# The first attention of a transformer kernel, recast as matmuls over groups of eight tokens

## The edit

The scores of eight tokens and their 16 heads become one 128x128 matmul. Each query and context tile (a unit) is split into bf16 parts high, mid and low; six combinations of them, 96 rows, are turned by TensorE and copied into stacks for queries and keys. Behind these stand 25 rows with large values that take the pairs of different tokens, and those above the diagonal, out of the softmax. The stacks are double: one of four sections of four tiles is in use while the next is prepared. A round takes four such groups, 512 score columns: TensorE computes the scores, VectorE the row maxima; the negated maxima, in two bf16 parts, are turned every four rounds; five rounds behind, TensorE computes the scores again with keys in rows and adds the maxima; ScalarE exponentiates; seven rounds behind, TensorE weighs the values, which are taken out of the key stack by a matmul, with a column of ones for the sum. The results are turned back, divided and added to x by VectorE. There are 64 rounds, all written out; the first eight units are split ahead of them, the other 24 between them. The quantising of the feed-forward weights moves to GpSimd in eight chunks (their scales are computed by VectorE in one piece), and turning these weights moves into the last rounds. The loads come in another order, and the mask rows are written by DMA.

```diff
-        QR = 4
-        NB = H // QR
-        PAIRS = [QR * QR * b * (b + 1) // 2 for b in range(NB + 1)]
...
+        NS, NC = 4, 4
+        ST = P * NC
+        NJ = P // 8
+        NBLK = NS * NJ
+        NMAC = NBLK // 4
+        NU = NS * 4
+        ROWS = 6 * HD + 8 + H + 1
+        S2_LAG, PV_LAG = 5, 7
+        C = zT[:].rearrange("p k n -> p (k n)").rearrange("p (t d) -> p t d", t=T)
+        zflat = zT[:].rearrange("p k n -> p (k n)")
+        qst, kst = [[arena[:, (2 * o + par) * H * ST // 2:(2 * o + par + 1) * H * ST // 2].bitcast(BF16)
+                     .rearrange("p (c n) -> p c n", c=NC) for par in range(2)] for o in range(2)]
+        a0 = 2 * H * ST
...
+        part_buf = [wspace[:, 768 * k:768 * k + 768].bitcast(BF16).rearrange("p (h a d) -> p h a d", h=H, a=6)
+                    for k in range(4)]
+        rest_buf = [wspace[:, 3072 + D * k:3072 + D * k + D].rearrange("p (h d) -> p h d", h=H) for k in range(4)]
+        zq = [wspace[:, 4096 + D * k:4096 + D * k + D] for k in range(2)]
...
+        prob = [sig[:, k, :] for k in range(4)]
+        mask_src = [work[P - QB:P, 1024 * o:1024 * o + 1024].bitcast(BF16) for o in range(2)]
+        val = [work[:, 2048 + 512 * k:2560 + 512 * k].rearrange("p (g v) -> p g v", v=QB) for k in range(2)]
+        out_t = [pt_more[:].rearrange("p a b c -> p (a b c)"), zflat[:, 0:4 * ST]]
...
+        def group(buf, c, j):
+            return buf[0:ROWS, c, P * j:P * j + P]
+        def split(u):
+            return u // 8, u // 2 % 4, u % 2
+        FIRST_UNITS = 8
...
+        QPOS = {"high": (0, 3, 2), "mid": (3, 2, 2), "low": (1, 1, 1)}
+        KPOS = {"high": (1, 3, 1), "mid": (0, 2, 5), "low": (4, 1, 1)}
...
+        UNIT_AT = {NJ * (u // 8 - 1) + (5, 6, 7, 9, 10, 11, 13, 14)[u % 8]: u for u in range(FIRST_UNITS, 8 * NS)}
+        Z_AT = {i - 4: u for i, u in UNIT_AT.items() if u % 2}
+        H_AT = {i - 3: u for i, u in UNIT_AT.items() if u % 2}
+        L_AT = {i - 1: u for i, u in UNIT_AT.items() if u % 2}
+        BACK_AT = {NJ * (sn + 2) + qq: (sn, qq) for sn in range(NS - 1) for qq in range(4)}
+        BN_AT = {NJ * (sn + 2) + 4 + k: NC * sn + k for sn in range(NS - 2) for k in range(NC)}
+        WEIGHTS_AT = {i: n for n, i in enumerate([i for i in range(NJ * 3, NBLK + 1) if i % 4 != 3])}
...
@@ gpsimd @@
+            def weight_chunk(k):
+                if k == 0:
+                    pool.wait_ge(scale_set, 1)
+                chunk = raw[:, GC * k:GC * k + GC, :]
+                each = [v[:, GC * k:GC * k + GC].unsqueeze(2).broadcast_to((P, GC, QB)) for v in (winv, wscale)]
+                wq.mark(pool.tensor_tensor(chunk, chunk, each[0], ALU.mult))
+                wq.wait()
+                wq.mark(pool.tensor_scalar(chunk, chunk, MAGIC, 1.0, ALU.add, ALU.mult))
+                wq.wait()
+                wq.mark(pool.tensor_scalar(chunk, chunk, -MAGIC, 1.0, ALU.add, ALU.mult))
+                wq.wait()
+                pool.tensor_tensor(chunk, chunk, each[1], ALU.mult).then_inc(w_ready, 1)
+            ks = Count(pool, k_step)
+            def key_parts0(u):
+                sn, k, _ = split(u)
+                if k == 0:
+                    pool.wait_ge(c_in[sn], 16)
+                pool.wait_ge(turn_done, 2 * (u - 3))
+                src, rest_ = C[:, NC * sn + k, :].rearrange("p (h d) -> p h d", h=H), rest_buf[u % 4]
+                ks.mark(pool.tensor_copy(part(u, "high"), wide(src, 3)))
+                ks.wait()
+                ks.mark(pool.tensor_tensor(rest_, src, part(u, "high")[:, :, 0, :], ALU.subtract))
+                ks.wait()
+                ks.mark(pool.tensor_copy(part(u, "mid"), wide(rest_, 2)))
+                ks.wait()
+                pool.tensor_tensor(part(u, "low")[:, :, 0, :], rest_, part(u, "mid")[:, :, 0, :], ALU.subtract)\
+                    .then_inc(k_ready, 1)
+            def query_mid(u):
+                pool.wait_ge(r_ready, nth(u) + 1)
+                pool.tensor_copy(part(u, "mid"), wide(rest_buf[u % 4], 2)).then_inc(m2_ready, 1)
+            for u in range(FIRST_UNITS, 8 * NS):
+                if u % 2 == 0:
+                    key_parts0(u)
+                else:
+                    query_mid(u)
+                    if u // 2 - 4 < 8:
+                        weight_chunk(u // 2 - 4)
...
@@ sync @@
+            def load_quarter(q):
+                sp.dma_start(C[:, 4 * q:4 * q + 4, :], ctx_dram[:, 4 * q:4 * q + 4, :]).then_inc(c_in[q], 16)
                 sp.dma_start(X[:, 4 * q:4 * q + 4, :], x_dram[:, 4 * q:4 * q + 4, :]).then_inc(x_in[q], 16)
-                sp.dma_start(C[:, 4 * q:4 * q + 4, :], ctx_dram[:, 4 * q:4 * q + 4, :]).then_inc(c_in[q], 16)
+            load_quarter(0)
+            load_quarter(1)
             sp.dma_start(rawg, A["L0_ffn_w_gate"].rearrange("(f p) i -> p f i", p=P)).then_inc(w_in, 16)
             sp.dma_start(rawu, A["L0_ffn_w_up"].rearrange("(f p) i -> p f i", p=P)).then_inc(w_in, 16)
             sp.dma_start(rawd, A["L0_ffn_w_down"].rearrange("(o p) i -> p o i", p=P)).then_inc(w_in, 16)
+            load_quarter(2)
+            load_quarter(3)
+            sp.wait_ge(mask_ready, 2)
+            for par in range(2):
+                for o in range(2):
+                    sp.dma_start((qst, kst)[o][par][6 * HD:ROWS],
+                                 mask_src[o][0:ROWS - 6 * HD].unsqueeze(1).broadcast_to((ROWS - 6 * HD, NC, H * P)))\
+                      .then_inc(mask_in, 16)
...
@@ scalar @@
+            def z_of(u):
+                sn, k, _ = split(u)
+                t = NC * sn + k
+                if k == 0:
+                    act.wait_ge(shift_ready, min(sn + 1, 2))
+                if u >= 4:
+                    act.wait_ge(r_ready, nth(u - 4) + 1)
+                act.activation(zq[k % 2], X[:, t, :], ACT.Identity, bias=shift[:, t:t + 1], scale=rstd[:, t:t + 1])\
+                   .then_inc(zq_ready, 1)
+            def high0(u):
+                sn, k, o = split(u)
+                if u >= 4:
+                    act.wait_ge(turn_done, 2 * (u - 3))
+                if o:
+                    act.wait_ge(zq_ready, u // 2 + 1)
+                elif k == 0:
+                    act.wait_ge(c_in[sn], 16)
+                src = zq[k % 2] if o else C[:, NC * sn + k, :]
+                act.copy(part(u, "high"), wide(src.rearrange("p (h d) -> p h d", h=H), 3)).then_inc(h_ready, 1)
+            def mid0(u):
+                act.wait_ge(r_ready, u + 1)
+                act.copy(part(u, "mid"), wide(rest_buf[u % 4], 2)).then_inc(m_ready, 1)
+            def take_half0(u):
+                sn = u // 8
+                act.wait_ge(turn_done, 2 * u + 1)
+                wait(act, a_second, NJ * (sn - 1))
+                wait(act, v_done, 4 * (sn - 1))
+                act.copy(half_stack(u, 0), half_psum(u, 0)).then_inc(half0_ready, 1)
+            def exp(b):
+                act.wait_ge(a_second, b + 1)
+                wait(act, a_weighed, b - 3)
+                act.activation(prob[b % 4], PS[:, 2 + b % 2, :], ACT.Exp, scale=float(HD) ** -0.5).then_inc(a_exp, 1)
+            def take_values(m):
+                act.wait_ge(v_done, m + 1)
+                wait(act, a_weighed, 4 * (m - 1))
+                act.copy(val[m % 2].rearrange("p g v -> p (g v)"), PS[:, 6, :]).then_inc(v_ready, 1)
+            def take_out(m):
+                act.wait_ge(a_weighed, 4 * m + 4)
+                wait(act, back_done, 4 * (m // 4 - 1))
+                act.copy(out_t[m // 4 % 2][:, ST * (m % 4):ST * (m % 4) + ST], PS[:, 4 + m % 2, :])\
+                   .then_inc(out_ready, 1)
             def copy_weights(n):
                 act.wait_ge(wt_done, n + 1)
+                act.copy(weight_group(n), PS[:, 6, :]).then_inc(wt_copied, 1)
+            for u in range(FIRST_UNITS + 1):
+                if u < FIRST_UNITS:
+                    if u % 2:
+                        z_of(u)
+                    high0(u)
+                if u >= 1:
+                    mid0(u - 1)
+                if u == 0:
+                    act.wait_ge(pat_ready, 1)
+                    act.copy(mask_src[1].rearrange("p (r n) -> p r n", r=H), mask_pat[P - QB:P, 1]
+                             .rearrange("p t h -> p (t h)").unsqueeze(1).broadcast_to((QB, H, P))).then_inc(mask_ready, 1)
+                if u >= 2:
+                    take_half0(u - 2)
+            take_half0(FIRST_UNITS - 1)
+            first_deviation(2, 4, T)
+            for i in range(NBLK + PV_LAG + 2):
+                if 0 <= i - S2_LAG < NBLK:
+                    exp(i - S2_LAG)
+                if i % 4 == 3 and i < NBLK:
+                    take_values(i // 4)
+                if i in UNIT_AT:
+                    take_half0(UNIT_AT[i])
+                if i % 4 == 3 and i >= 11:
+                    take_out(i // 4 - 2)
+                if i in Z_AT:
+                    z_of(Z_AT[i])
+                if i in H_AT:
+                    high0(H_AT[i])
+                if i in WEIGHTS_AT:
```

(274 more changed lines are left out.)

283 lines of the change are left out of this document (68 added, 215 removed).

## What the kernel has to compute

```python
x = x + L0_xattn(layernorm(x), ctx, ctx)      # the part that changes
x = x + L0_ffn(layernorm(x), ...)             # 4-bit weights, 16-bit activations
x = x + L1_xattn(layernorm(x), ctx, ctx, ...) # 16 heads over 256 positions
x = x + L1_ffn(layernorm(x), ...)             # 8 experts, one for each token

def L0_xattn(q, k, v):                 # NHEADS = 16, hd = 16
    qh = q.reshape(B, S, 16, 16); kh, vh likewise
    scores = einsum('bsqd,bskd->bsqk', qh, kh) / sqrt(16)   # among the 16 heads of one token
    scores = where(tril(ones(16, 16)), scores, -1e18)
    return einsum('bsqk,bskd->bsqd', softmax(scores), vh).reshape(B, S, 256)
```

## The kernel as it stood

| what | before |
|---|---|
| median of 3 runs | 902.53 us (901.86 to 902.84) |
| the profiled execution, its own time | 907.02 us |
| span of the profiled execution | 905.2 us |
| mean granted clock of TensorE | 0.892 |
| busy in the span: PE, PEld | 710.5 us (78%), 517.2 us (57%) |
| busy in the span: DVE, ACT, POOL | 596.8 us (66%), 322.1 us (36%), 296.5 us (33%) |
| instructions | 13,370 |

### One profiled run, no edit

The page is one execution under the profiler, slowest core; times in us unless marked ns, Lnnn a source line. Parts: engine busy times, 40 slices in busy tenths (PEclk is TensorE's granted clock), DMA queues, the critical chain, the costliest instruction groups (busy, mean ns, idle before and its releaser), DMA issues.

```text
span 905.2 us, 13370 instructions
## 1 busy us (share of the span) xinstructions
PE 710.5 (78%) x4102; PEld 517.2 (57%) x4103; DVE 596.8 (66%) x1145; ACT 322.1 (36%) x556; POOL 296.5 (33%) x269
## 2 busy tenths in 40 slices
PE   3999999997799830009967989988998796379996
PEld 3788887876344310008755767766676473247674
DVE  7799999989533993784535776686677642523332
ACT  1211111114545884213333654655654532012221
POOL 3576667763001993950001001001001000034442
PEclk9999999998899975558977999999999975579998
DMA  9200000000000000000092000000000024022320
GB/s 309 63 1 0 0 0 0 0 0 1 0 0 0 0 1 0 0 0 0 1 351 67 13 2 13 12 0 12 0 0 23 16 102 163 23 74 87 98 85 18
DMA packets 24255, 34.76 MB, mean 38 GB/s; under 512 B 2014, under 2 KB 19680, under 8 KB 23968
## 3 DMA queue, kind: packets, MB, share of 16 engines
q1 hardware_dynamic: 21280, 26.23, 8.6%
q0 software_dynamic: 2944, 8.13, 3.0%
HBM read 27.80 MB, written 7.47 MB: 39 GB/s over the span
## 4 chain that ended last, share of the span: by engine, by line
PE 47%; DVE 30%; issue 11%; POOL 5%; ACT 4%; DMA 2%; DVEq 1%; SPq 0%; POOLq 0%; ACTq 0%
DVE arena L1038 7%; PE PS L1633 7%; PE PS L1654 5%; PE PS L1859 5%; PE PS L1874 4%; PE PS L1775 4%; PE PS L1693 3%; DVE negm L1346 3%; PE PS L1578 3%; PE PS L1761 2%; PE PS L1749 2%; PE PS L1763 2%; DVE arena L212 2%; PE PS L1723 2%; POOL sig L534 1%
## 5 line engine op out<-in xcount | busy, mean ns | idle before, releaser
L1578 PE MATMUL PS<-arena,ident 128*128 128x160 f32 x512 | 141.5, 447 | 0.0
L1578 PEld LDWEIGHTS PS<-arena,ident 128*128 128x128 f32 x512 | 106.2, 211 | 29.4
L1654 PE MATMUL PS<-wspace,work 128*128 128x256 f32 x192 | 44.3, 396 | 80.4 <-DVE work L1247 80.4
L1346 DVE TENSOR_REDUCE negm<-PS 128x2 f32<-128x512 f32 x128 | 86.6, 685 | 14.9 <-PE PS L1749 14.4
L1633 PE MATMUL PS<-zT,wspace 128*128 (+1 forms) x192 | 87.5, 608 | 8.2 <-ACT arena L789 4.2
L1038 DVE TENSOR_TENSOR arena<-z,arena 128x256 f32<-128x256 f32 (+1 forms) x64 | 90.6, 1475 | 0.7 <-ACT z L714 0.7
L1654 PEld LDWEIGHTS PS<-wspace,work 128*128 128x128 f32 x192 | 38.3, 200 | 86.9 <-DVE work L1247 81.2
L212 POOL TENSOR_TENSOR arena<-small,arena 128x768 f32<-128x768 f32 (+1 forms) x32 | 72.5, 2286 | 3.5 <-POOL small L500 3.4
L576 POOL CAST zT<-wspace 128x1536 bf16<-128x1536 f32 x7 | 10.3, 1467 | 188.5 <-DVE wspace L1293 188.5
L1633 PEld LDWEIGHTS PS<-zT,wspace 128*128 128x128 f32 x192 | 36.0, 193 | 59.1 <-issue 41.8
L1761 PE MATMUL PS<-arena 96*128 96x256 bf16 x256 | 66.6, 285 | 2.3 <-ACT sig L892 1.8
(11 more groups left out here) (238 smaller groups left out, 1455.0 us busy)
## 6 DMA issues: line engine op xcount, KB each, us to landing
arena<-in_L_ffn_W_dram SPq DMA_DIRECT2D x2, 4096.0 KB, 21.2
X<-in_x_dram SPq DMA_DIRECT2D x4, 512.0 KB, 8.5
arena<-in_ctx_dram SPq DMA_DIRECT2D x4, 512.0 KB, 9.4
rows_zx<-X SPq DMA_DIRECT2D x4, 512.0 KB, 3.7
rows_zx<-zT SPq DMA_DIRECT2D x4, 512.0 KB, 3.0
arena<-in_L_ffn_b_dram SPq DMA_DIRECT2D x1, 2048.0 KB, 6.9
sig<-in_ctx_dram SPq DMA_DIRECT2D x4, 256.0 KB, 2.8
work<-in_ctx_dram SPq DMA_DIRECT2D x4, 256.0 KB, 2.8
```

The source lines that it names most:

```text
L1346: dve.tensor_reduce(negm[:, :, h], s_bank[h % 2], AX.X, ALU.max, negate=True).then_inc(max_done, 1)
L1578: ins = pe.matmul(PS[:, par, 0:PAIRS[NB]], ident[:], prod[par][:, :, d], start=False, stop=(d == HD - 1))
L1654: ins = pe.matmul(PS[:, 6 + par, 0:D], ok[par][:, f, :], downT[:, f, :], start=(f == 0), stop=(f == KF - 1))
```

## Timing with the edit

The edit cost 8.6% of the run time.

The changed kernel takes 980.8 us (median of 4, 974.79 to 985.36) against 902.68 us (median of 4): 1.0862 times the time before, 95% interval 1.0795 to 1.0929. It was forecast faster, at 886 us, and is 78 us slower.

A forecast was written before the change was run, and what follows sets the result against it. TensorE was to bound the loop at 143 us, VectorE and ScalarE close behind; with about 50 us before and 15 after, the stage ends near 206 instead of 218.6 us. With some overlap about 16 us saved: 886 us, between 864 and 908.

The forecast's parts named there:

- the price of a matmul: Loop of the first attention, TensorE: a 128-column bf16 matmul costs 0.074 us, so a round's twelve score matmuls take 0.89 us.
- the clock of the old fp32 stage: First attention before the change: TensorE busy 60.0 us from 60 to 120 us, with the clock at 1.00.
- The rival named ahead: Loop rounds: four engines hand over in order; at 2.5 us a round, stage ends at 225, kernel 909 us; slower: 0.18.
- The maximum that VectorE takes each round: Loop, VectorE: 0.685 us a round, within an estimated 1.6 to 1.7 us a round with its other work.
- ScalarE's copy of half a turned tile into its stack: Loop, ScalarE: 1.0 us for each half stack, within an estimated 1.6 to 1.7 us a round with its other work.
- Removing the products: First attention: the change takes away the products, GpSimd's weighting and the fp32 adding matmuls; VectorE was busy 59.99 of 60 us.
- 50 us to the first scores: Before the loop: eight units split first, then VectorE's twelve statistics and a reduction of 4,608 weights, so about 50 us.
- 143 us of rounds: Loop, TensorE: 64 rounds 102 us, 384 transposes 28, turning back and weights 13: 143 us, 2.2 us a round.
- 15 us of drain: End of the first attention's stage, after the rounds: drain and turning back take 15 us.

## Review

### Why the prediction was wrong: the second scores change their row count at every matmul, and the clock stayed low for most of the loop

- **The cause.** The changed kernel took 980.8 us against 902.68. Its second scores are pairs of bf16 matmuls of 128 columns: the product of keys and queries over 121 rows, and a matmul over 48 rows that adds the negated row maxima. With these 48 rows filled up with zeros to 96, and the computation the same, the kernel took 898.46 us against 904.34 for the kernel before, 0.9919 times (0.9885 to 0.9953). The loss thus comes from matmuls of 121 and of 48 rows taking turns, 512 in all. At the full clock each starts 0.16 us after the last, against 0.06 us when neighbours have 121 and 96 rows. With every second pair turned round, which leaves four changes of the row count a round instead of eight, the kernel took 925.4 us, and only the matmuls at a change were late.
- **What the skill says of it.** The Trainium skill, "TensorEngine Tiling (Array Packing)", section Tiling Modes, states that changing the tiling mode drains TensorE, and lists tilings of 64 and of 128 rows. If 48 rows run in the first and 121 and 96 in the second, this is that drain; no run shows in which tiling a matmul ran. The traces agree in where the 0.10 us is lost, and it is they that give the price.
- **The step that failed: the price of a matmul.** The prediction priced all twelve score matmuls of a round, four for the first scores and eight for the second, at 0.074 us each, from 128-column transposes of the second attention, which run eight at a time, all alike, in a stage that ran at a clock of 0.97. In the loop the second scores cost 0.16 us each at the full clock and 0.22 us at the low one. The loop of 64 rounds took 228 us (first scores at 55.71 us, end of the last weighing at 283.7), 3.6 us a round, where 2.2 were forecast.
- **What was left out: the clock.** The prediction names the clock of the old fp32 stage, 1.00, and prices the new loop as if it kept it. The new loop got 0.56, 0.59 and 0.50 between 60 and 215 us although TensorE was busy for 149.3 of these 155 us. A round (weighing, first and second scores) takes 2.77 us at the low clock (135.36 to 138.13 us) and 1.87 at the full one (249.07 to 250.94). The 16 transposes that prepare one query or context tile take 1.87 and 1.02 us (at 141.20 and 223.58 us on the chain). In that stretch 39 rounds and 21 preparations pass, 88% of the time at the low clock: (39 x 0.90 + 21 x 0.85) x 0.88 = 47 us at most, an estimate from these rows. The change of rows alone, at the full clock, is 512 x 0.10 = 51 us. The two make 98 us. With 96 rows not all of it comes back: TensorE is then idle for 25.2 us between 60 and 205 us, where it was idle for 5.7 between 60 and 215 us, and the clock there is 0.94 and not 1.00. That leaves less than 79 us, and the stage measured 75.0 us shorter (291.14 to 216.16 us).
- **The cause of the low clock.** This is shown in part. The changed kernel and its three variants enter the loop alike, at 0.50 to 0.52 between 50 and 60 us, where TensorE mostly waits. With 96 rows the clock is 1.00 between 80 and 90 us; in the changed kernel it is 0.63 there, and 0.56 and 0.59 from 60 to 120 and from 120 to 180 us. With half of the changes gone it was, in the same two stretches, 0.87 and 0.89, with none left 0.89 and 0.97, and with 128 matmuls of 512 columns added for nothing 0.77 to 0.94, at no cost in time (977.12 us). So it was higher in each run that left the array less to wait for or gave it more to stream. The changes alone do not keep it down: from 222 to 282 us they go on at 1.00, with fp32 matmuls where the transposes had been, and what raised the clock there was not tested. The Trainium skill, "TensorE: Matmul & The Clock Gate", Part 1, says that the throttled clock is the default and that activity releases it. These runs agree; they add that a TensorE that the profile calls 96% busy can still be held at 1.2 GHz. How the two causes share the 80 us was worked out, not measured apart.
- **The rival named ahead had the sign and the wrong reason.** It was that four engines hand each round to each other, at 2.5 us a round and 909 us. In the changed kernel TensorE was idle for 5.7 of 155 us: it hardly waited for anybody. Hand-offs came out only with the maxima over 96 rows, where TensorE was idle for 25.1 us of 120.
- **What held.** The maximum that VectorE takes each round (0.684 us, forecast 0.685) and ScalarE's copy of half a turned tile into its stack (1.008 against 1.0) came as priced; VectorE's copy of the other half took 1.22 us where the second attention's copy takes 0.68, off the path. Removing the products freed VectorE and GpSimd as said. The forecast's terms, 50 us to the first scores, 143 us of rounds and 15 us of drain, add up to 208 us and not 206. With 96 rows they measured 57.9, 151 and 7 us: the stage ends at 216.16 us (before: 218.56). The mended kernel gains about 6 us, not 16, and most of it lies behind the stage (680.8 us to the end of the span instead of 686.6): the late start and the hand-offs took most of what the stage should have saved.

### What to carry to other kernels

Before pricing a matmul from another stage, look at its neighbours: when matmuls of few rows take turns with matmuls of many, fill the few up with zero rows (here 96 beside 121 was free and 48 beside 121 was not; where between them the cost begins was not tested), or order them so that like follows like. When a change takes dense fp32 matmuls away, do not carry their clock over; check the granted clock in the loop, since a TensorE that looks busy can be at half of it, as 0.50 to 0.59 was here.

### What the runs showed of the hardware

- Between matmuls of 48 and 121 rows the weight load starts with its matmul (242.61 and 242.62 us); at 96 and 96 rows in the second attention it runs ahead (680.51 for a matmul at 680.62). 96 beside 121 rows costs nothing: the load is 0.05 us ahead and the starts are 0.05 to 0.06 us apart. Nor do 48 beside 48 rows (0.06 us).
- Twice the contraction rows, 96 instead of 48, cost no time by themselves; here they saved 80 us.
- The clock was 1.2 GHz for most of a stretch in which the profile shows TensorE busy for 57.7 of 60 us (0.56), and it was higher, 0.77 to 0.94, when matmuls whose output nobody reads were added.
- The change between 48 and 121 rows costs about the same time at either clock: starts 0.16 instead of 0.06 us apart at the full one, 0.22 us instead of 0.117 (the transposes, 1.87 us for 16) at the low one.
